# Double layer norms folded into one, and the experts' second product turned onto token partitions

## What was changed

The two norms in a row are computed from one mean and one variance: with variance v, the scale of both together is 1 / sqrt((1 + eps) v + eps^2). Where the plainly normed stream is also needed as a residual, its scale 1 / sqrt(v + eps) is spread into two further PSUM banks and multiplied in after the other. The experts' second product takes the hidden activations as the stationary operand and the expert's weights as the moving one, in blocks of 128 tokens, so that tokens lie on the partitions; VectorE multiplies by a weight per partition and accumulates in `y`. At the end `y` is transposed and added to `x`. In the capped stage the kept weights are transposed back to tokens on partitions (`keep_pe`). VectorE's loop over experts is unrolled.

```diff
@@ Norm
-    rstd = sb("rstd", [P, 2, NT])
+    rstd = sb("rstd", [P, 4, NT])
...
+        PLAIN = (5, 4)
...
-                                      rstd[:, 1, at:at + 1].broadcast_to([P, P]), ident)
+                                      rstd[:, 2, at:at + 1].broadcast_to([P, P]), ident)
                 mm.then_inc(self.spread_ready, 1)
+            for b in self.parts if plain else ():
+                for j in range(self.BLOCKS):
+                    at = self.BLOCKS * b + j
+                    mm = pe.transpose(PS[:, self.PLAIN[b], P * j:P * j + P],
+                                      rstd[:, 3, at:at + 1].broadcast_to([P, P]), ident)
+                mm.then_inc(self.spread_ready, 1)
...
+            if twice:
+                act.activation(rstd[:, 0, :], var, ACT.Sqrt, bias=const("eps2"), scale=1.0 + EPS)
+                act.activation(rstd[:, 1, :], var, ACT.Sqrt, bias=const("eps")).then_inc(self.std_ready, 1)
...
+            k = 2 if twice else 1
+            dve.reciprocal(rstd[:, 2:2 + k, :], rstd[:, 0:k, :]).then_inc(self.rstd_ready, 1)
...
+            for b in self.parts if plain is not None else ():
+                dve.wait_ge(self.spread_ready, n("dve", self.spread_ready))
+                dve.tensor_tensor(plain[:, b, :], xc[:, b, :], PS[:, self.PLAIN[b], :], ALU.mult)\
+                   .then_inc(self.plain_ready, 1)
@@ PairAttention
         def pe(self, pe):
             norm.wait(pe, "pe")
-            norm.pe(pe, self.h0, None)
-            norm.wait(pe, "pe")
...
+                if bank == 4:
+                    pe.wait_ge(norm.plain_ready, 2)
@@ Experts
         def gate_dve(self, dve):
...
             if not self.capped:
-                for b in range(B):
-                    dve.wait_ge(self.g_turned, self.past["g_turned"] + b + 1)
-                    dve.tensor_copy(self.wT[:, S * b:S * b + S], PS[0:E, 6 + b, :]).then_inc(self.wT_ready, 1)
+                dve.wait_ge(self.g_ready, self.past["g_ready"] + 1)
                 return
...
+            dve.wait_ge(self.kept, self.past["kept"] + 1)
+            order.link(dve, dve.tensor_copy(w, logits))
...
         def outward_pe(self, pe, u):
...
-            for c in range(FF // P):
-                mm = pe.matmul(PS[:, 4 + u % 2, :], self.w2[:, e % 2, c, :], self.h[:, u % 2, c, :],
-                               start=(c == 0), stop=(c == FF // P - 1))
+            for j in range(S // P):
+                for c in range(FF // P):
+                    mm = pe.matmul(PS[:, 4 + u % 2, P * j:P * j + P], self.h[:, u % 2, c, P * j:P * j + P],
+                                   self.w2[:, e % 2, c, :], start=(c == 0), stop=(c == FF // P - 1))
             mm.then_inc(self.y_prod, 1)
...
-        def spread_pe(self, pe, u):
...
+        def keep_pe(self, pe):
+
+            pe.wait_ge(self.wT_ready, self.past["wT_ready"] + 2)
+            for t in range(NT):
+                mm = pe.transpose(PS[:, 6, E * t:E * t + E], self.wT[:, P * t:P * t + P], ident[0:E, 0:E])
+            mm.then_inc(self.kept, 1)
+
+        def sum_pe(self, pe, b):
+
+            pe.wait_ge(self.y_used, self.past["y_used"] + 2 + E * B - B + b + 1)
+            for j in range(S // P):
+                mm = pe.transpose(PS[:, b, P * j:P * j + P], self.y[:, S // P * b + j, :], ident)
+            mm.then_inc(self.y_out, 1)
...
-            self.spread_pe(pe, 0)
-            self.spread_pe(pe, 1)
             for u in range(4, E * B + 2):
                 self.outward_pe(pe, u - 2)
-                self.spread_pe(pe, u - 2)
                 if u < E * B:
                     self.hidden_pe(pe, u)
+            for b in range(B):
+                self.sum_pe(pe, b)
...
-            with dve.Fori(0, E // 2) as i:
...
-                    dve.tensor_tensor(self.y[:, u % 2, :], PS[:, 4 + u % 2, :],
-                                      self.wb[:, bass.ds(i * 2 + slot, 1), b, :].rearrange("p a s -> p (a s)"),
-                                      ALU.mult).then_inc(self.y_used, 1)
...
-                    dve.tensor_tensor(x[:, b, :], x[:, b, :], self.y[:, u % 2, :], ALU.add).then_inc(self.y_step, 1)
...
+            for u in range(E * B):
+                e, b = divmod(u, B)
+                dve.wait_ge(self.y_prod, self.past["y_prod"] + u + 3)
+                if e:
+                    dve.wait_ge(self.y_used, self.past["y_used"] + u + 1)
+                for j in range(S // P):
+                    t = S // P * b + j
+                    src, weight = PS[:, 4 + u % 2, P * j:P * j + P], self.g[:, 0, t, e:e + 1]
+                    if e:
+                        ins = dve.scalar_tensor_tensor(self.y[:, t, :], src, weight, self.y[:, t, :], ALU.mult, ALU.add)
+                    else:
+                        ins = dve.tensor_scalar(self.y[:, t, :], src, weight, None, ALU.mult)
+                ins.then_inc(self.y_used, 1)
+            for b in range(B):
+                dve.wait_ge(self.y_out, self.past["y_out"] + b + 1)
+                dve.tensor_tensor(x[:, b, :], x[:, b, :], PS[:, b, :], ALU.add).then_inc(x_ready, 1)
@@ the order of the parts, on VectorE (ScalarE and TensorE alike)
-        norm.dve(dve, x, pair.h0)
+        norm.dve(dve, x, xn, column("pa_ln1w"), column("pa_ln1b"), twice=True, plain=pair.h0)
...
-        norm.dve(dve, x, latents.h0)
-        norm.wait(dve, "dve")
-        norm.dve(dve, latents.h0, xn, column("la_g2"), column("la_b2"))
+        norm.dve(dve, x, xn, column("la_g2"), column("la_b2"), twice=True)
         latents.dve(dve)
-        norm.dve(dve, x, h7)
-        norm.wait(dve, "dve")
-        norm.dve(dve, h7, xn, column("m3_g"), column("m3_b"))
+        norm.dve(dve, x, xn, column("m3_g"), column("m3_b"), twice=True, plain=h7)
+        dve.wait_ge(norm.plain_ready, 4)
```

More of the change, by code:

```diff
@@ L158, in __init__ @@
             self.normed = sem(tag + "_normed")
+            self.plain_ready = sem(tag + "_plain_ready")
             self.uses = {}
@@ L165, in build, with pe @@
         BLOCKS = S // P
-        def pe(self, pe, src, src_ready):
+        PLAIN = (5, 4)
+        def pe(self, pe, src, src_ready, plain=False):
             self.uses["pe"] = self.uses.get("pe", 0) + 1
@@ L185, in pe, with act @@
                     mm = pe.transpose(PS[:, self.banks[b], P * j:P * j + P],
-                                      rstd[:, 1, at:at + 1].broadcast_to([P, P]), ident)
+                                      rstd[:, 2, at:at + 1].broadcast_to([P, P]), ident)
                 mm.then_inc(self.spread_ready, 1)
-        def act(self, act):
+            for b in self.parts if plain else ():
[4 more added lines that the diff above has]
+                mm.then_inc(self.spread_ready, 1)
+        def act(self, act, twice=False):
             self.uses["act"] = self.uses.get("act", 0) + 1
@@ L195, in act, with dve @@
             act.wait_ge(self.var_ready, n("act", self.var_ready))
-            act.activation(rstd[:, 0, :], PS[:, self.banks[self.parts[0]], 0:B * self.BLOCKS], ACT.Sqrt,
-                           bias=const("eps")).then_inc(self.std_ready, 1)
-        def dve(self, dve, src, dst, gamma=None, beta=None):
+            var = PS[:, self.banks[self.parts[0]], 0:B * self.BLOCKS]
+            if twice:
+                act.activation(rstd[:, 0, :], var, ACT.Sqrt, bias=const("eps2"), scale=1.0 + EPS)
+                act.activation(rstd[:, 1, :], var, ACT.Sqrt, bias=const("eps")).then_inc(self.std_ready, 1)
+            else:
+                act.activation(rstd[:, 0, :], var, ACT.Sqrt, bias=const("eps")).then_inc(self.std_ready, 1)
+        def dve(self, dve, src, dst, gamma=None, beta=None, twice=False, plain=None):
             self.uses["dve"] = self.uses.get("dve", 0) + 1
@@ L206, in dve @@
             dve.wait_ge(self.std_ready, n("dve", self.std_ready))
-            dve.reciprocal(rstd[:, 1, :], rstd[:, 0, :]).then_inc(self.rstd_ready, 1)
+            k = 2 if twice else 1
+            dve.reciprocal(rstd[:, 2:2 + k, :], rstd[:, 0:k, :]).then_inc(self.rstd_ready, 1)
             for b in self.parts:
@@ L213, in dve @@
                 else:
-                    c.link(dve, dve.tensor_tensor(xc[:, b, :], xc[:, b, :], PS[:, self.banks[b], :],
+                    c.link(dve, dve.tensor_tensor(dst[:, b, :], xc[:, b, :], PS[:, self.banks[b], :],
                                                   ALU.mult))
-                    dve.tensor_scalar(dst[:, b, :], xc[:, b, :], gamma, beta, ALU.mult, ALU.add)\
+                    dve.tensor_scalar(dst[:, b, :], dst[:, b, :], gamma, beta, ALU.mult, ALU.add)\
                        .then_inc(self.normed, 1)
+            for b in self.parts if plain is not None else ():
+                dve.wait_ge(self.spread_ready, n("dve", self.spread_ready))
+                dve.tensor_tensor(plain[:, b, :], xc[:, b, :], PS[:, self.PLAIN[b], :], ALU.mult)\
+                   .then_inc(self.plain_ready, 1)
     norm = Norm("ln")
@@ L883, in act @@
         def act(self, act):
-            norm.act(act)
```

(56 more changed lines are left out.)

## The computation

```python
def _layernorm(x, axis=-1, eps=1e-05):
    m = jnp.mean(x, axis=axis, keepdims=True)
    v = jnp.var(x, axis=axis, keepdims=True)
    return (x - m) / jnp.sqrt(v + eps)
...
def _ln(x, w, b):                      # L1_ffn; L3_xattn and L3_ffn alike
    mu = jnp.mean(x, -1, keepdims=True)
    var = jnp.var(x, -1, keepdims=True)
    return (x - mu) * jax.lax.rsqrt(var + EPS) * w + b
...
# L1_ffn: hidden_states is the plainly normed x and is also the residual of the part
ln1 = _ln(hidden_states, ln1_weight, ln1_bias)
...
hidden_after_attn = hidden_states + attn_out @ proj_weight.T
...
# L3_ffn: x is the plainly normed stream, and also the residual
xn = (x - mu) * jax.lax.rsqrt(var + EPS) * gamma + beta
logits = jnp.einsum('btd,ed->bte', xn, router_w)
probs = jax.nn.softmax(logits / TEMP, axis=-1)
w, idx = jax.lax.top_k(probs, K)
wdense = jnp.sum(jax.nn.one_hot(idx, E, dtype=w.dtype) * w[..., None], axis=-2)
h = jax.nn.silu(jnp.einsum('btd,edf->betf', xn, W1))
y = jnp.einsum('betf,efd->betd', h, W2)
out = jnp.einsum('bte,betd->btd', wdense, y)
return out + res
```

## Baseline

| | before |
|---|---|
| median of 3 executions | 2099.93 us (2095.89 to 2102.11) |
| the profiled execution | 2101.94 us, span 2100.1 us |
| TensorE busy | 1715.3 us, 82% |
| VectorE busy | 1339.7 us, 64% |
| ScalarE busy | 890.9 us, 42% |
| chain that ended last | PE 60%, DVE 29%, ACT 5% |
| experts' stages in the trace | about 406 to 546 us, and 1958 to 2097 us |
| double norms in the trace | about 356 to 375, 1581 to 1599 and 1937 to 1958 us |

### Profiler output for the unedited kernel

One profiled execution on the slowest core, in us unless ns is written; L12 is line 12 of the kernel. 1 busy time (PEld: TensorE's weight loads), 2 busy tenths in 40 slices (PEclk: granted clock), 3 DMA queues, 4 the chain that ended last, 5 costly groups with the idle time before them and its releaser, 6 DMA issues.

```text
span 2100.1 us, 41247 instructions
## 1 busy us (share of the span) xinstructions
PE 1715.3 (82%) x16955; PEld 1070.2 (51%) x16955; DVE 1339.7 (64%) x2398; ACT 890.9 (42%) x1604; POOL 637.0 (30%) x993
## 2 busy tenths in 40 slices
PE   3004277699777999999899998999877999999998
PEld 1002145343363655656556655656654777776443
DVE  5896865421476878888778877887744565554311
ACT  1001123333333565556556655656543454544333
POOL 0000012000026767656656765766610000000000
PEclk7555598799898999999999999999998999999899
DMA  3000001101004532433333423532201000000010
GB/s 89 19 3 12 0 3 32 26 30 30 3 0 134 141 103 78 124 104 99 92 107 94 134 77 82 140 79 82 79 22 41 1 1 2 1 2 6 25 30 30
DMA packets 73799, 113.30 MB, mean 54 GB/s; under 512 B 16086, under 2 KB 36156, under 8 KB 73582
## 3 DMA queue, kind: packets, MB, share of 16 engines
q1 hardware_dynamic: 72798, 110.43, 18.9%
q10 hardware_dynamic: 816, 0.24, 0.0%
HBM read 83.98 MB, written 27.50 MB: 53 GB/s over the span
## 4 chain that ended last, share of the span: by engine, by line
PE 60%; DVE 29%; ACT 5%; issue 4%; DMA 1%; ACTq 0%; POOL 0%; SPq 0%; DVEq 0%; POOLq 0%
PE PS L1321 7%; PE PS L1038 6%; PE PS L1046 5%; PE PS L2008 4%; PE PS L1510 3%; PE PS L1955 3%; PE PS L1977 3%; DVE al_pick L446 3%; PE PS L1558 3%; DVE st_t L1364 2%; DVE st_ss L1369 2%; DVE st_r L1356 2%; PE PS L1424 2%; PE PS L1057 2%; DVE al_hist L418 1%
## 5 line engine op out<-in xcount | busy, mean ns | idle before, releaser
L1397 POOL TENSOR_TENSOR st_r<-st_r,st_t 128x512 f32<-128x512 f32 x192 | 243.5, 1273 | 252.0 <-DVE st_t L1364 252.0
L1321 PE MATMUL PS<-st_wqkv,st_xs 128*128 128x512 f32 x576 | 302.5, 610 | 16.3 <-DVE st_xs L1571 9.7
L1412 POOL TENSOR_TENSOR st_r<-st_r,st_gy 128x512 f32<-128x512 f32 x192 | 196.5, 1054 | 3.8
L1356 DVE TENSOR_TENSOR st_r<-PS,st_rot 128x512 f32<-128x512 f32 x192 | 130.0, 677 | 90.6 <-ACT st_sqh L1340 90.2
L2070 ACT ACTIVATE la_p<-PS,la_nmx 128x589 f32<-128x589 f32 x128 | 95.0, 747 | 133.6 <-DVE la_nmx L2101 133.6
L2101 DVE TENSOR_REDUCE la_nmx<-PS 128x1 f32<-128x589 f32 x128 | 92.7, 766 | 91.7 <-PE PS L1963 91.7
L1133 DVE TENSOR_TENSOR m_y<-PS,m_wb 128x512 f32<-128x512 f32 x32 | 22.1, 691 | 184.3 <-ACT m_wb L1106 184.3
L1340 ACT ACTIVATE st_sqh<-PS 128x512 f32<-128x512 f32 x192 | 114.1, 594 | 56.1 <-PE PS L1321 56.1
L1364 DVE TENSOR_TENSOR st_t<-PS,st_rot 128x512 f32<-128x512 f32 x192 | 130.6, 680 | 0.0
L1369 DVE TENSOR_REDUCE st_ss<-st_sqh 128x8 f32<-128x512 f32 x192 | 129.8, 676 | 0.0
L1038 PE MATMUL PS<-xn,m_w 128*128 128x512 f32 x256 | 122.5, 625 | 0.0
(11 more groups left out here) (315 smaller groups left out, 3613.6 us busy)
## 6 DMA issues: line engine op xcount, KB each, us to landing
st_v_out<-st_v SPq DMA_DIRECT2D x48, 512.0 KB, 2.6
st_vv<-st_v_out SPq DMA_DIRECT2D x96, 256.0 KB, 4.2
st_vv<-st_v_out SPq DMA_DIRECT2D x96, 192.0 KB, 4.5
st_wqkv<-in_st_wqkv SPq DMA_DIRECT2D x18, 512.0 KB, 5.8
m_w<-in_m_w SPq DMA_DIRECT2D x32, 256.0 KB, 3.0
st_vv<-st_v_out SPq DMA_DIRECT2D x72, 64.0 KB, 1.9
st_wo<-in_st_wo SPq DMA_DIRECT2D x6, 512.0 KB
st_w<-in_st_w SPq DMA_DIRECT2D x6, 341.0 KB
```

The lines of the kernel that those rows point to most:

```text
L1321: pe.matmul(PS[:, 2 + m % 2, :], self.xs[:, b, P * t:P * t + P], self.wqkv[:, l % 2, k, 512 * half:512 * half + 512], start=True, stop=Tru ...
L1356: dve.tensor_tensor(h3(self.r[:, t % 2, c, :]), h3(ps), self.rot[:, k, 0, t, :].unsqueeze(1) .broadcast_to([P, 8, D2]), ALU.mult)
L1397: pool.tensor_tensor(r, r, self.t2[:, c % 2, :], ALU.add).then_inc(self.added, 1)
L1412: pool.tensor_tensor(r, r, y[:, 8 * c:8 * c + 8].unsqueeze(2).broadcast_to([P, 8, D2]), ALU.mult)\
```

## Forecast, written ahead of the run

The prediction took TensorE to bound the experts and an unfilled chain through TensorE, VectorE and ScalarE the double norms. Norms 28, spreads 27, turned product -5, edges 3.5 - 2 + 1 gave 52.5 us less: 2047 us, range 2033 to 2060.

## Measured

The kernel now needs 2.8% less time.

| | before | after |
|---|---|---|
| median of 4 executions | 2101.02 us | 2041.99 us (2036.04 to 2045.97) |
| ratio | | 0.9721, 95% interval 0.9699 to 0.9742 |
| the profiled execution | 2101.94 us, span 2100.1 us | 2036.04 us, span 2034.3 us |

By the medians the change saves 59.0 us; by the interval, 54 to 63 us.

The account below looks back on a forecast made before the run.

Parts of the forecast that it names:

- The norms: Double norms: folding the second norm saves about 10 us before the latents, 10 at the last, 8 in the pair stage; 28.
- The extra spread of the plain scale: Pair stage's norm: this spread and the keys' products remain on TensorE, so 8 us saved there instead of 10.
- The turned product: Experts' second product as 32 passes of 128 columns: 3.6 us a unit against 3.43, giving back 5 us over 32 units.
- the slow outcome: Experts' second product: each pass waits 0.19 us for its weight load, unit 6.1 us, total about 2128 us; slower given 0.03.
- The prediction's bounds of 3.5 and 3.9 us: Turned second product: range per unit, from eight 128-column passes in 0.87 us mid-stream and sixteen after a wait in 2.05.
- VectorE's four weighted sums: Experts' stages: VectorE's four weighted sums in each unit were claimed to stay hidden; no time was charged for them.
- The weight spread: Experts' loops: 13 spreads a stage leave, 2 x 13 x 1.05 = 27 us saved.
- The edges: Starts and ends of the experts' stages: 3.5 us saved, 2 us lost and 1 us gained.
- The last stage's start: Last experts' stage: it loses its turn and the wait for spread weights, 3.5 us saved.
- The stages' ends: Ends of the experts' stages: 1 us gained.
- The capped stage's restart: Capped experts' stage: turning weights back and adding the residual later makes it 2 us worse.
- the sum: Whole kernel: 28 + 27 - 5 + 3.5 - 2 + 1 = 52.5 us less, about 2047 us.

## Looking back

### Why the prediction was right, and where two of its steps missed

The prediction said 2047 us, 52.5 us less, and the kernel took 2042.0, 59.0 us less. The main cause is what it named: two kinds of work left a chain that had nothing to hide them, the second norm of each pair and the products that spread the experts' token weights over the partitions. With the norms alone folded the kernel went from 2100.4 to 2077.7 us, and with the experts' second product alone turned to 2066.9.

Below, a unit is one expert and half the tokens: a first product of eight passes of 512 columns and a second product behind it. The pair stage is the attention right ahead of the first mixture of experts, the capped stage the first mixture of experts, the last stage the second. One pass is one matmul instruction.

**The norms, forecast at 28 us: right.** The claim was that each second norm lies whole on the chain and that only the gamma and beta pass and a second root come back. From the first norm's mean product to the first product behind the norms, the stretches before and after were 19.6 and 10.5 us in the pair stage, 18.6 and 8.8 before the latents, 18.4 and 8.9 before the last experts: 9.1, 9.7 and 9.6 us, 28.4 together. The extra spread of the plain scale cost nothing at the last norm of the profiled execution: the logits started 0.04 us after VectorE had applied gamma and beta. In the pair stage it lies on the chain with 1.71 us, as the prediction allowed for there.

**The turned product, forecast at 3.6 us a unit against 3.43: right, it took 3.57.** It consists of 32 passes with a weight load each, and the slow outcome, near 2128 us, rested on each pass waiting for its load of 0.19 us. The passes followed each other every 0.112 us, so loads and passes overlap:

```profile
L1062 PE MATMUL PS<-m_w,m_h 128*128 128x128 f32 x512 | 59.4, 275 | 0.0
L1062 PEld LDWEIGHTS PS<-m_w,m_h 128*128 128x128 f32 x512 | 59.4, 192 | 6.7 <-issue 6.7
```

That is the group view of the last experts' stage after: 512 loads of 192 ns laid end to end would be 98 us, yet TensorE spent 59.4 us there and never idled in front of them. The Trainium skill ("TensorE: Matmul & The Clock Gate", section "Step-by-step: what each phase is for") says that TensorE can pull a weight load ahead of matmuls in flight when it goes to the background weight buffer; the trace agrees that loads run beneath matmuls, with 32 loads in 3.57 us. The prediction's bounds of 3.5 and 3.9 us are only in part in its rows: eight passes in 0.87 us give 3.48, but sixteen in 2.05 us, doubled, give 4.1. VectorE's four weighted sums take 4 x 0.344 us = 1.4 us at most of a unit of 7.01, so they stay hidden, as forecast.

**The weight spread, forecast at 1.05 us each: the step that was mis-sized.** A spread is a product of 8 contraction rows and 512 columns behind each second product. The mean unit went from 8.11 to 7.01 us, by 1.10, while the second product grew by 0.14. So a spread had cost 1.25 us. The missing 0.20 us stood in another row, the first product of the next unit, 3.63 us before and 3.44 after; the prediction read 3.63 as its own time. In 26 units that is 5.2 us. Twelve units of the capped loop and thirteen of the last gave 13.3 and 14.4 us, 27.7 together, where 22 were forecast for 26 spreads and the slower second products. The runs showed the cause: in the changed kernel, with an unused product of 8 contraction rows put back, the first product went back to 3.63 us and the unit to 8.26 us; with the same product on 128 rows it cost 0.86 us, its 512 columns' time, and the first product stayed at 3.43. The next weight load began only as the 8-row product ended (at 2008.32 us, the product ending at 2008.39); behind the 128-row product it began 0.6 us ahead of the end (2007.57 against 2008.16). The Trainium skill ("TensorEngine Tiling (Array Packing)", section "Key Properties") says that changing the tiling mode drains TensorE. Read as a change from the whole array to a row group and back, the two runs agree: 0.19 us going in and 0.20 coming out. That the array is in another mode for 8 rows is that reading; the runs show the price of the changed number of rows.

**The edges.** The last stage's start, where a transpose of the weights and a wait for the first spread went, was forecast at 3.5 us and gave 3.6. The stages' ends were forecast at 1 us and gave 1.6 and 0.8. The capped stage's restart after its weights are known was forecast 2 us worse and was 2.6 worse: from the end of the fourth first product to the start of the fifth it took 7.50 us before and 10.14 after. The size is near, but partly by luck. The wait is 0.8 us longer, the spread's 1.05 us are gone, and 2.9 us were added by a cause that was not in the sum: the second product at the restart took 6.54 us at a mean granted clock of 0.56, for the greater part the lower of its two levels (1.2 and 2.4 GHz), where before it took 3.67 us at 1.00. TensorE had been idle for all but 0.6 of the 3.6 us ahead of it. The same 6.54 us came in two more kernels with folded norms and this gap. The idle time alone does not explain it, though. With the turned experts alone the same 3.6 us went ahead of a product of 5.44 us. With the folded norms alone the wait was that of the kernel before, and the product took 5.36 us. With VectorE's residual additions moved ahead in the changed kernel the gap was 2.2 us and the product took 5.44 us. What sets the clock there stays open.

**The clock, absent from the sum.** In the profiled execution after, the last stage's logits (the router's product at its start) took 1.95 us and its first eight products 6.97. Before, they took 3.59 and 9.15, 3.8 us more:

```profile
1957.84 3.59 PE PS L1070 x16
1961.43 9.15 PE PS L1038 x16
```

Before, the granted clock was 0.50 in the second norm and in the logits; after, it was 1.00 in the logits, and TensorE had idled through one norm less. In the capped stage the first eight products went from 10.01 us at a granted clock of 0.70 to 8.41 us at 0.83, 1.6 us more. Of the 13.3 us by which the two profiled executions differ beyond the forecast, the loops give 5.7, these clocks 5.4 and the stages' ends 1.4. This is no certain gain. Among five profiled kernels with folded norms the logits ran at or near the full clock in four (1.95 to 2.21 us) and at 1.2 GHz in one (3.58 us, and 9.34 for the eight products). Whether it is part of why the profiled execution is 6 us faster than the median is not shown.

**What no difference here explains.** The attention and the six-layer stack, untouched by any kernel, took 1029.8 to 1042.8 us from one profiled execution to the next. With the norms alone folded they took 7.6 us more than before, and that execution was 26.0 us shorter than the one before, though its norms and last stage add up to 31.9. Their TensorE clock differs by slices: in the last 117 us of the stack the granted clock was 0.93 to 0.94 in the three executions where the stretch took over 1040 us, and 0.96 to 0.97 in three of the four where it took 1030 to 1034, with 0.94 in the fourth. So the clock may have a part in it; what moves this stretch is not accounted for. The Trainium skill ("TensorE: Matmul & The Clock Gate", section "What's actually happening") says that one and the same kernel shows different numbers of matmuls at the low clock from run to run. The traces fit that: the same code ran here at a granted clock of 0.93 to 0.97 in that slice, though in kernels that differ elsewhere.

### What to carry to other kernels

Where one engine runs back to back, cost an inserted small product by the difference it makes to the whole repeating unit, not by its own row: part of its price can stand in the row behind it, as it did here where the number of contraction rows changes. A chain that alternates between engines and fills none of them is worth as much as it lasts, so two norms in a row, folded into one, gave back 9.7 of the 11.4 us of the second one before the latents. Check a gain of a few microseconds stretch by stretch between anchors, for one untouched stretch alone moved by 13 us here.

### What the runs showed of the hardware that was not expected

A product of 8 contraction rows and 512 columns costs 1.05 us itself and 0.20 us in the product of 128 rows behind it; the same product on 128 rows costs 0.86 us and nothing behind it. By these two numbers a spread with 120 more rows of zero weights would cost 0.39 us less in each unit, an estimate that leaves out the filling of the rows.

Thirty-two f32 passes of 128 columns, each with weights of its own, took 3.57 us against 3.44 us for eight passes of 512 columns: a weight load for every 128 columns cost 4%.

The same product behind the same wait ran at different granted clocks from kernel to kernel. After 3.6 us with 0.6 us of small transposes in it the first second product behind the wait in the capped stage took 6.54 us in the changed kernel and 5.44 us with the norms run twice. After 1.7 us from spread to product it took 3.67 us before and 5.36 us with the norms folded. Whether the work ahead of the stage or the single execution did this is open; behind the 3.6 us with folded norms the 6.54 us came in three traces of three.
